# Two self attentions unrolled, with tiled scores, a feature-by-token weighing and double buffers

### What does this kernel compute?

```python
# layer 0: no mask, pre-norm, residual
qkv = (zn @ W_qkv + b_qkv).reshape(b, n, 3, H, DH)      # b 16, n 56, H 16, DH 8
scores = einsum('bhqd,bhkd->bhqk', q, k) * scale
attn = softmax(scores, axis=-1)
msa = einsum('bhqk,bhkd->bhqd', attn, v)
out = z + msa_cat @ W_proj + b_proj
# layer 1: the same with a causal mask, rotary q and k, and 4 heads of k and v for 16 of q
```

### What was edited?

Scores are four matmuls on quarters of the array (64 rows by 64 columns): a row half holds 8 heads, so `kx` has 8 heads wide instead of 16. The keys of the first attention are spread for all pairs ahead, those of the second into a ring of three. The weighing gives features by tokens: 16 matmuls with 32 value columns as the stationary operand, and 8 with a mask that sum the probabilities, on four column groups. Shifted scores, probabilities, transposes and output banks are doubled. The projection reads the result without a transpose, in two halves; its bias is folded with that of the values into one row, which GpSimd adds to the residual. ScalarE takes over the doubling of tokens and half of the values; the rotations of the second attention read PSUM on VectorE.

```diff
     def scores(i):
-        pe.wait_ge(heads_spread[L], 2 * i + 2)
-        pe.wait_ge(at_query[L], i + 1)
-        for n in range(2):
-            for s in range(2):
-                ins = T.matmul(bank[5 * odd + n][SLOT * s:SLOT * (s + 1), 0:HCOLS], t["qs"][:, s, :],
-                               t["kx"][s][:, HALF * n:HALF * (n + 1), :], start=True, stop=True)
+        pe.wait_ge(heads_spread[L], i + 1)
+        if i >= 2:
+            pe.wait_ge(taken, i - 1)
+        k = 2 * (i % t["ring"])
+        for s in range(2):
+            for n in range(2):
+                r = slice(ROWS2 * n, ROWS2 * (n + 1))
+                ins = T.matmul(bank[4 + 2 * (i % 2) + n][SLOT * s:SLOT * (s + 1), 0:HCOLS], t["qT"][r, 2 * i + s, :],
+                               t["kx"][r, k + s, :, :].rearrange("p h k -> p (h k)"), start=True, stop=True)
...
     def weigh(i):
         pe.wait_ge(at_pT[L], 2 * i + 2)
-        if not first:
-            pe.wait_ge(at_msa[L], 2 * i)
-        o = bank[4][:, 0:2 * HEADS * (DH + 1)].rearrange("p (s j d) -> p s j d", s=2, j=HEADS // 2)
-        for j in range(HEADS // 2):
-            ins = T.matmul(o[:, :, j, :], t["pT"][:, j, :],
-                           t["v"][:, ds(2 * i, 2), j, :, :].rearrange("p b e d -> p b (e d)"), start=True, stop=True)
+        if i >= 2:
+            pe.wait_ge(at_msa[L], i - 1)
+        o, pT = bank[i % 2], t["pT"][i % 2]
+        for s in range(2):
+            for u in range(2):
+                for c in range(GROUPS):
+                    T.matmul(o[GD * c:GD * (c + 1), SLOT * s:SLOT * (s + 1)], t["v"][:, 2 * i + s, c, GD * u:GD * (u + 1)],
+                             pT[:, 2 * c + u, SLOT * s:SLOT * (s + 1)], start=(u == 0), stop=(u == 1))
+        for u in range(2):
+            for c in range(GROUPS):
+                ins = T.matmul(o[GD * c:GD * (c + 1), P:2 * P], slotmasks[L][:, u, :], pT[:, 2 * c + u, :],
+                               start=(u == 0), stop=(u == 1))
...
+    scores(0); values_out(); scores(1)
+    for i in range(PAIRS):
+        if 1 <= i < PAIRS - 1:
+            scores(i + 1)
+        transpose_probs(i)
+        if i == 0:
+            T.matmul(bank[1][:, 0:D], vbias.to_broadcast([P, P]), w, start=True, stop=True).then_inc(bias_psum[L], 1)
+        else:
+            weigh(i - 1)
+    project_half(0)
+    weigh(PAIRS - 1)
+    project_half(1)
...
     def normalise(i):                                   # VectorE
+        o = bank[i % 2]
+        V.reciprocal(t["rs"][:, i % 2], o[:, P:2 * P])
+        V.tensor_tensor(YT[:, 2 * i:2 * i + 2, :].rearrange("p b q -> p (b q)"), o[:, 0:P], t["rs"][:, i % 2], ALU.mult)
...
     def fold(w, x, banks, done):                        # halves of the array in turn
-        for n in range(4):
-            for k in range(4):
+        for low in range(2):
+            for k in range(4):
+                for half in range(2):
```

More of the change, by code:

```diff
@@ L52, in build @@
     KV1 = 4
-    WVO_BANKS = (0, 1, 6, 7)
+    WVO_BANKS = (6, 0, 7, 1)
     QP_BANKS, QX_BANKS = (5, 6), (7, 2)
-    V0_BANKS = (7, 4, 2, 3)
+    V0_BANKS = (2, 3, 0, 1)
+    MSA_BANKS, G_BANKS = (4, 2), (3, 5, 6, 7)
+    ROWS2 = D // 2
+    GH = HEADS // 2
+    GROUPS = 4
+    GD = D // GROUPS
+    VSTEP = 6 * DH
     RING = 4
@@ L115, in build, with attention_buffers, value_buffer, value_slots @@
         wo0 = sb("wo0_sb", [P, HEADS // 2, D], scope=sa)
-        def attention_buffers(scope, tag):
-            t = {}
+        def attention_buffers(scope, tag, v, pr, ring):
+            t = {"v": v, "pr": pr, "ring": ring}
             t["qT"] = sb(f"qT{tag}", [P, BATCH, SLOT], scope=scope)
             t["kT"] = sb(f"kT{tag}", [P, BATCH, SEQ], scope=scope)
[L123 to L132, removed]
-            return t
+            t["kx"] = sb(f"kx{tag}", [P, 2 * ring, GH, SEQ], scope=scope)
+            t["sh"] = [sb(f"sh{tag}{s}", [P, 2, GH, SEQ], scope=scope) for s in range(2)]
+            t["rs"] = sb(f"rs{tag}", [P, 2, P], scope=scope)
+            t["mx"] = sb(f"mx{tag}", [P, 2, 2, GH], scope=scope)
+            with ExitStack() as early:
+                t["twice"] = sb(f"twice{tag}", [P, BATCH, 2 * SEQ], scope=early)
+            t["pT"] = [sb(f"pT{tag}{s}", [2 * SEQ, HEADS // 2, P], scope=scope) for s in range(2)]
+            return t
+        def value_buffer(scope, tag):
+            return sb(f"v{tag}", [2 * SEQ, BATCH, GROUPS, 2 * VSTEP], scope=scope)[:]
+        def value_slots(v, e):
+            return v.rearrange("p b c (u x) -> p (b c) u x", x=VSTEP)[:, :, :, e * DH:(e + 1) * DH]
         pbias = sb("pbias", [P, D], scope=sa)
-        att = [attention_buffers(sa, "a"), None]
+        pfold = sb("pfold", [P, D], scope=sa)
+        slotmasks = [sb("slotmask_a", [2 * SEQ, 2, GD], scope=sa)]
+        att = [attention_buffers(sa, "a", value_buffer(sa, "a"), [sb(f"pra{s}", [P, HEADS * SEQ], scope=sa)[:] for s in range(2)], PAIRS), None]
         sa.close()
@@ L192, in build @@
         hact = [sb(f"hact{s}", [P, FC, BATCH, SLOT], scope=sC) for s in range(2)]
-        ytmp = [sb(f"ytmp{s}", [P, PAIRS // 2, D], scope=sC) for s in range(2)]
+        ytmp = [WVO[:, 4 * s:4 * s + 4, :] for s in range(2)]
         def gate_buffers(scope, tag, ne):
@@ L203, in build @@
         gate0 = gate_buffers(sC, "c", E0)
+        v1buf = value_buffer(sC, "d")
         sC.close()
         sD = ExitStack()
-        att[1] = attention_buffers(sD, "d")
-        rot = [sb(f"rot{n}", [P, BATCH, SEQ], scope=sD) for n in range(4)]
+        att[1] = attention_buffers(sD, "d", v1buf, [wvo_flat[:, s * HEADS * SEQ:(s + 1) * HEADS * SEQ] for s in range(2)], 3)
+        afold = sb("afold", [P, D], scope=sD)
         sD.close()
@@ L262, in two @@
             return [sem(f"{name}{n}") for n in range(2)]
-        heads_spread, at_query = two("heads_spread"), two("at_query")
+        heads_spread = two("heads_spread")
         at_scores, at_max, at_shift = two("at_scores"), two("at_max"), two("at_shift")
@@ L436, in rsqrt, with spread_all, add_bias @@
                     G.tensor_tensor(rstd[:, c], vare[:, c], neghalf[:, c], ALU.pow).then_inc(ln_rstd, 1)
-            def spread_heads(L, b, s):
+            def spread_all(L, ready):
                 t = att[L]
-                G.tensor_tensor(t["kx"][s][:], t["kT"][:, ds(b, 1), :].to_broadcast([P, HEADS, SEQ]),
-                                headmask[:].unsqueeze(2).to_broadcast([P, HEADS, SEQ]), ALU.mult).then_inc(heads_spread[L], 1)
-            def spread_all(L):
-                for s in range(2):
[L446 to L451, removed]
+                for i in range(PAIRS):
+                    if i % HALF_TILES == 0:
+                        pool.wait_ge(ready, i // HALF_TILES + 1)
+                    if i >= t["ring"]:
+                        pool.wait_ge(at_scores[L], i - t["ring"] + 1)
+                    b, k = slice(2 * i, 2 * i + 2), 2 * (i % t["ring"])
+                    bc = [P, 2, GH, SEQ]
+                    G.tensor_tensor(t["kx"][:, k:k + 2], t["kT"][:, b, :].unsqueeze(2).to_broadcast(bc),
+                                    headmask[:].unsqueeze(1).unsqueeze(3).to_broadcast(bc), ALU.mult).then_inc(heads_spread[L], 1)
+            def add_bias(L, fold):
+                pool.wait_ge(bias_ready[L], 1)
+                G.tensor_tensor(X[:], X[:], fold[:].unsqueeze(1).to_broadcast([P, PAIRS, D]), ALU.add).then_inc(bias_added, 1)
+            G.memset(att[0]["v"][:], 0.0).then_inc(constants_set, 1)
             rsqrt(1)
             rsqrt()
-            pool.wait_ge(consts_loaded, 4 * DMA)
-            pool.wait_ge(k0_ready, 2)
-            spread_all(0)
+            pool.wait_ge(consts_loaded, 5 * DMA)
+            spread_all(0, k0_ready)
             pool.wait_ge(ln_out, 2 * PAIRS)
             G.tensor_tensor(X[:], X[:], Z[:], ALU.add).then_inc(xz_ready, 1)
+            pool.wait_ge(xz_ready, 1)
+            add_bias(0, pfold)
             rsqrt(1)
@@ L503, in _ @@
             rsqrt()
+            G.memset(att[1]["v"][:], 0.0).then_inc(constants_set, 1)
             with pool.Fori(0, E0) as e:
@@ L541, in to_d_major, with double_tokens, attention, exponentials @@
                         A.activation(dst, bank[h][:], ACT.Identity, scale=gamma, bias=beta).then_inc(zT_ready, 1)
-            def attention(L, bias):
+            def double_tokens(L):
+                for h in range(2):
+                    act.wait_ge(zT_ready, turns[0] - 1 + h)
+                    A.activation(att[L]["twice"][:, HALF * h:HALF * (h + 1), :].rearrange("p b (n q) -> p b n q", n=2),
+                                 halves(HT, h).unsqueeze(2).to_broadcast([P, HALF, 2, SEQ]), ACT.Copy).then_inc(twice_ready, 1)
+            def attention(L, late_values):
                 t = att[L]
-                with act.Fori(0, PAIRS) as i:
+                def exponentials(i):
                     act.wait_ge(at_shift[L], i + 1)
```

(229 more changed lines are left out.)

83 lines of the change are left out of this document (39 added, 44 removed).

### What does the profiler show before the change?

How to read it: one execution, slowest core, us unless ns; L and a number is a source line. 1 busy time by engine, 2 the same in 40 slices (tenths; PEclk the granted TensorE clock), 3 DMA queues, 4 the chain that set the end, 5 groups by cost and what they waited for, 6 DMA issues and landing times.

```text
span 1182.1 us, 18350 instructions
## 1 busy us (share of the span) xinstructions
PE 1065.2 (90%) x6076; PEld 857.0 (73%) x6076; DVE 726.2 (61%) x1710; ACT 631.1 (53%) x1401; POOL 267.3 (23%) x205
## 2 busy tenths in 40 slices
PE   5788799999999999999999999997999578798874
PEld 3565588888888888888888888854777445655654
DVE  4634577777877787777778777704001567343496
ACT  2323577777777777777777777603323213143341
POOL 3510312322132213221322132000112343000110
PEclk9968999999999999999999999997999878598898
DMA  4000100111001100101010100004456100068000
GB/s 127 1 26 1 53 27 27 40 39 52 26 33 45 46 31 28 50 29 49 26 52 26 52 26 26 1 0 115 135 154 196 30 1 1 1 187 232 1 1 16
DMA packets 25319, 59.32 MB, mean 50 GB/s; under 512 B 2724, under 2 KB 16036, under 8 KB 25284
## 3 DMA queue, kind: packets, MB, share of 16 engines
q1 hardware_dynamic: 25284, 58.85, 16.2%
HBM read 58.39 MB, written 0.46 MB: 50 GB/s over the span
## 4 chain that ended last, share of the span: by engine, by line
PE 75%; DVE 8%; ACT 6%; issue 6%; POOL 3%; DMA 2%; POOLq 0%; DVEq 0%; SPq 0%; ACTq 0%
PE psum L1252 11%; PE psum L1244 6%; PE psum L1246 6%; PE psum L1245 6%; PE psum L1260 5%; PE psum L1262 5%; PE psum L1261 5%; PE psum L1383 5%; PE psum L1375 4%; PE psum L1150 3%; PE psum L1171 2%; PE psum L1334 2%; ACT work L605 2%; POOL cT_lo L491 2%; PE psum L1350 2%
## 5 line engine op out<-in xcount | busy, mean ns | idle before, releaser
L894 DVE TENSOR_REDUCE work<-psum 128x1 f32<-128x500 f32 x336 | 224.9, 677 | 96.7 <-PE psum L1246 96.2
L605 ACT ACTIVATE work<-psum,work 128x500 f32<-128x500 f32 x336 | 222.9, 679 | 33.3 <-DVE work L896 33.3
L1252 PEld LDWEIGHTS psum<-ident_sb,work 128*125 128x125 f32 x1344 | 194.5, 186 | 29.1 <-DVE pTB_lo L910 2.4
L1252 PE MATMUL psum<-ident_sb,work 128*125 128x128 f32 x1344 | 203.6, 276 | 0.0
L1244 PE MATMUL psum<-cT_hi,q_hi 128*128 128x500 f32 x336 | 151.1, 450 | 11.1 <-ACT work L605 5.9
L612 ACT ACTIVATE pTB_hi<-psum 125x512 fp32r<-125x512 f32 x192 | 111.3, 602 | 63.1 <-PE psum L1252 61.1
L1246 PE MATMUL psum<-cT_hi,q_lo 128*128 128x500 f32 x336 | 131.4, 391 | 0.0
L1245 PE MATMUL psum<-cT_lo,q_hi 128*128 128x500 f32 x336 | 130.6, 389 | 0.0
L910 DVE TENSOR_TENSOR pTB_lo<-psum,pTB_hi 125x512 fp32r<-125x512 f32 x192 | 119.8, 680 | 8.5 <-ACT pTB_hi L612 8.4
L612 ACT ACTIVATE pTA_hi<-psum 125x512 fp32r<-125x512 f32 x144 | 86.1, 598 | 71.4 <-PE psum L1252 71.0
L484 POOL TENSOR_TENSOR q_lo<-qs,q_hi 128x128 fp32r<-128x128 f32 (+1 forms) x32 | 36.8, 1150 | 260.2 <-ACT q_hi L590 260.2
(11 more groups left out here) (235 smaller groups left out, 1845.0 us busy)
## 6 DMA issues: line engine op xcount, KB each, us to landing
craw<-ctx_in SPq DMA_DIRECT2D x16, 750.0 KB
ctraw<-ctxT_in SPq DMA_DIRECT2D x16, 750.0 KB, 4.1
ect<-ctxT_in SPq DMA_DIRECT2D x16, 750.0 KB, 8.2
ecr<-ctx_in SPq DMA_DIRECT2D x16, 672.0 KB
w1s<-w_in SPq DMA_DIRECT2D x8, 256.0 KB, 2.8
w2s<-w_in SPq DMA_DIRECT2D x8, 256.0 KB, 2.9
ecr<-ctx_in SPq DMA_DIRECT2D x16, 78.0 KB
fw_sb<-fw_in SPq DMA_DIRECT2D x2, 512.0 KB, 5.3
```

The costliest lines, as they stand in the source:

```text
L605: A.activation(prow[t % 2][:, c * CW:(c + 1) * CW], bank[c][:, 0:CW], ACT.Exp, bias=nmax[:, t % 2:t % 2 + 1], accum_out=csum[:, t, c:c + 1 ...
L894: V.reduce_max(cmax[:, t % 2, c:c + 1], bank[c][:, 0:CW], AX.X).then_inc(chunk_max, 1)
L1252: ins = T.transpose(bank[3 + c][0:KW, j * P:(j + 1) * P], prow[t % 2][:, (CB * c + j) * KW:(CB * c + j + 1) * KW], ident[:])
```

### What were the times without the change?

| what | value |
|---|---|
| median of three runs | 1190.88 us |
| the profiled execution | 1183.95 us (span 1182.1 us) |
| TensorE busy | 1065.2 us, 90% |
| VectorE / ScalarE / GpSimd busy | 726.2 / 631.1 / 267.3 us |
| granted TensorE clock, mean | 0.942 |
| granted clock 24.6 to 57.7 / 57.7 to 71.2 / 71.2 to 90.3 us | 1.00 / 0.75 / 0.64 |
| granted clock 935 to 955 / 955 to 980 / 980 to 1000 us | 0.66 / 0.79 / 0.91 |

### What was predicted before the run?

The prediction saw no engine full in the self attentions, only a loop across TensorE and VectorE set by waits. Savings of 24 us in the first and 27 us in the second sum to 51 us: 1140 us, range 1121 to 1160.

### Did it help?

Run time went down by 5.0%.

The changed kernel takes 1131.87 us (median of four runs, 1127.21 to 1133.19) against 1191.47 us (1189.4 to 1193.52): a ratio of 0.9503 with a 95% interval of 0.9479 to 0.9527. The medians differ by 59.6 us. The spans of the two profiled executions differ by less, 1182.1 to 1131.2 us, as the one of before was quicker than any of its timed runs.

A forecast was written before the change was run, and what follows sets the result against it.

The forecast's parts named there:

- a pair's scores wait for a query copy: First attention: scores start 5.54 us apart because VectorE makes the query copy only after normalising an earlier pair.
- Doubles the buffers, so what is left is work: Both self attentions: with the query copy removed and buffers doubled, only the engines' work remains in each pair's step.
- The normalisation was put at 0.7 us: VectorE in both self attentions: a normalisation of some 0.7 us, within about 3 and 4.5 us a pair.
- The weighing was bounded at 2.62 us: TensorE's weighing grows from 16 passes in 1.92 us to 48; the cross attention's 2.62 us is the upper bound.
- the rival of passes that do not overlap: TensorE's weighing: 48 passes at 0.12 us, 5.8 us a pair, giving 1207 us; chance of slower 0.04.
- The scores were put at 0.9 us: TensorE's scores in the self attentions: should halve to about 0.9 us if four tiles run together.
- VectorE's work in the second attention was put at 4.5 us a pair: Second attention: maximum and subtraction of 1.09 us each, one more addition, normalisation of some 0.7 us: about 4.5 us.
- a path of 8 us over two pairs: Self attentions: from a pair's maximum to the scores two pairs on costs about 8 us, so 4 us a pair.
- the quicker start: First attention: a quicker fold ahead, with eight 4.2 us steps, brings the last normalisation from 82.1 to about 64 us.
- The tails behind the last normalisations: Transposes, copy and bias matmuls go: first attention's 12.8 us become about 7; the second attention's tail saves 7 us.
- the second attention's start: Second attention: rotations straight from PSUM start the scores about 6 us earlier.

### Why the time was forecast well, and the reason badly

The forecast was 1140 us with a range of 1121 to 1160, the measured time 1131.87. The direction and the size held; the cause given for the old step did not, and the size was in part luck: gains that were larger than forecast and losses that nobody forecast partly cancelled.

**Main cause.** Most of the gain is the shorter step from pair to pair: 5.5 to 3.58 us in the first attention and 6.9 to 4.44 in the second, which with its ends makes 34 of 60 us saved in the stretches that changed. In the first attention the step had three limits, one under the other. The upper one was a pair of loops of equal length: the query copy behind the normalisation, and the spreading of keys (3.33 us) behind each pair's scores into the only buffer. Taking the copy alone from the old kernel gained nothing (ratio 1.0024), taking both loops away gained 17 us (0.9848). Taking the spreading loop alone away was not run. Putting only the spreading loop back into the new kernel cost 14 us, 6.2 of them in the second attention, where it was the lengthened subtractions that the chain ran over. Beneath the loops lay TensorE, with 4.6 us of transposes, scores and weighing a pair. The new matmuls take 1.06 + 0.98 + 1.06 us at their quickest, and VectorE's 3.42 us a pair are left as the limit. With the scores alone put back on two tiles the new kernel took 1134.73 us, 2.9 us more, at the edge of what the runs can tell; what the new weighing gives by itself was not run, and the 26 us at the ends are read from the traces alone.

**The second attention** is not explained in full. Without the two loops the old kernel kept 5.3 to 5.5 us a pair there, on a chain through VectorE, ScalarE and TensorE. Four of its eight old subtractions took 1.92 to 2.41 us, each begun while GpSimd was spreading keys; the other four took 1.09. Two of the long ones lie on the old chain. In the changed kernel one of eight is long. What this gave was not tested by itself.

**The clock** is a rival that no run took apart. Part of the old step and of the old ends ran slow: the scores of the last two pairs of the first attention took 3.26 and 3.21 us against 1.72, at a granted clock of 0.51 and 0.54, the lower of the two levels (1.2 of 2.4 GHz), and the output matmuls behind them took in part 0.43 us a piece against 0.22. The new steps from 34.9 to 54 us ran at 1.00; the last weighing, at 0.57, took 1.86 us against 1.06. How much of the 60 us is the clock's stays open.

**The step that failed: "a pair's scores wait for a query copy".** They waited for two things, and the copy was only the later, by 0.07 to 0.09 us in five pairs; the forecast never counted GpSimd's spreading, though the change halves it and moves it ahead. The old kernel without the copy took 1192.27 us against the 1188.79 measured beside it, where by this step it would have been quicker. The time came out because the change removes both loops, which is luck as far as this step goes.

**"Doubles the buffers, so what is left is work".** The end of it is right, the means is wrong: with single buffers again the new kernel took 1131.96 us.

**Sizes.** The normalisation was put at 0.7 us and takes 1.25: its reciprocal now runs over 128 columns and takes 0.955 us, where one over 16 columns took 0.256. The weighing was bounded at 2.62 us by the cross attention's 48 passes and takes 1.06, 0.022 us a pass, so the rival of passes that do not overlap, at 0.12 us each, did not come. The scores were put at 0.9 us and take 0.98, where they took 1.72. The Trainium skill's page "TensorEngine Tiling (Array Packing)", section Key Properties, says that tiles load and multiply independently and in parallel; these scores agree, with a factor of 1.75 for twice the tiles. VectorE's work in the second attention was put at 4.5 us a pair, though the terms named add up to about 4.0; with the longer normalisation it is the measured 4.44. The steps were put at 4.2 us, from a path of 8 us over two pairs and a low clock, and at 5.2 us; 3.58 and 4.44 were measured, and the path over two pairs takes 7.17. Beside eight shorter steps the quicker start was left some 7 us of the first attention's gain, and gave 3.6. In all the first attention was to give 24 us and gave 27.6, the second 27 and 32.4: 60.0 for 51, of which the fill named below took 5.1 back.

**The ends.** The tails behind the last normalisations were put at 6 and 7 us and gave 8.0 and 9.0; the second attention's start was put at 6 us and gave 5.2. Here the mechanism fits the traces: no output transposes, no copy, no bias matmuls, a first half that is projected while the last pair is still at work.

**What was not foreseen.** GpSimd's fill of the second attention's value buffer, 5.22 us, fell on a layer norm of VectorE, which took 7.02 us for 2.15. With the fill moved behind that layer norm the norm took 2.14 us again and the kernel 1125.95 us, 5.9 us less, though the intervals overlap (0.9412 to 0.9521 of the time before, against 0.9479 to 0.9527). The rest of what the trace gave back, some 4 us, lies mostly in the last two stages, whose work did not change. The second cross attention, from residual to residual, took 82.61 us before and 85.06 after, with a context load of 23.38 and 24.56 us on its chain. The granted clock over the last 75 to 78 us was 0.82 against 0.85, and the stretch from the last cross attention's residual to the last addition, 70.84 us before and 73.23 after, took 70.83 in the run with the fill moved. That the last stage's loss is the clock was not tested by itself.

### What carries over to other kernels?

Where an instruction waits for several things, look up when each of them was ready: a chain names only the last, and two loops of one length hide each other until both are cut. Compare two steps only at one granted clock: the same loop took 5.44 us and 6.9 in one run. Before buffers are doubled, add up each engine's own work in one step; an engine that is already full in program order gains nothing from them. Look also at where a change's set-up work lands: a fill that is free on its own engine can hold another one up.

### What did the runs show of the hardware?

One GpSimd fill held VectorE up completely, not in part: seven of the eight normalisations kept about 0.34 us, one took 5.42 us while the fill of 5.22 us ran, and ended 0.08 us after it. The Trainium skill's page "SBUF — State Buffer", section "SBUF: two separate sides", says that the two engines share a port pair as an exclusive lock, held for a whole instruction; the length of this block agrees.

With each pair's keys spread twice over, the subtractions that read PSUM stayed at 1.09 us beside GpSimd's spreading, while those with both inputs in SBUF rose from 1.09 to a median of 2.06 us. In the kernel before the latter took 1.92 to 2.41 us when they began during a spreading, and 1.09 us when they did not.

A VectorE reciprocal took 0.256 us for 64x16 and 0.955 us for 128x128, where a multiplication of the latter size took 0.291 us.
